# Mixing the relation bases: 15 steps of 128 rows with a built selection matrix, against 16 steps of 120 rows with a sliding window

## The chip, the cores and the metric

The kernel runs on one core of a Trainium2 chip. Its time is the device time of the whole program, in microseconds (us); a lower time is better. Three runs of the kernel before gave 5085.19, 5089.71 and 5092.02 us, median 5089.71.

## What is computed

A graph network with 10000 nodes of 512 features and 5000 edges, four stages one after the other: a relational graph network of two layers, a mixture-of-experts feed-forward, a second graph network of four layers, and a quantized feed-forward. The change touches only the preparation of the weights of the first stage:

```python
def rgcn_gate_layer(x, row, col, edge_type, basis, att, gate_w, root, bias):
    H = x.shape[1]
    w = jnp.einsum('rb,bio->rio', att, basis)      # 2 relations, 30 bases, 512 x 512
    x_j = x[col]
    msgs = []
    for r in range(NUM_RELATIONS):
        gate = jax.nn.sigmoid(x_j @ gate_w[r, :, 0])
        msgs.append(gate[:, None] * x_j @ w[r])
    msg = jnp.where((edge_type == 0)[:, None], msgs[0], msgs[1])
    agg = jax.ops.segment_sum(msg, row, num_segments=x.shape[0])
    return agg + x @ root + bias
h = jax.nn.relu(rgcn_gate_layer(x, row, col, edge_type, basis1, att1, gate_w1, root1, bias1))
out = rgcn_gate_layer(h, row, col, edge_type, basis2, att2, gate_w2, root2, bias2)
```

Each of the two layers has a basis of 30 x 512 x 512 floats (31.5 MB) and weighs it with a 2 x 30 matrix `att`. All of it is in the same precision before and after the change.

## The kernel before, in words

The program is a row of phases with a barrier between them. The first, `front_phase` (called the front here; its tiles have names that begin with `order_`), does three things at a time: it ranks the edges by their two node numbers (a sort by counting, with one-hot matrices on TensorE), it normalizes the rows of x (40 groups of 256 rows, read to `x`, written to `normed`), and it mixes the bases. The rest of the program uses what it left in memory.

The mixing works in blocks. A block is 64 input rows of the weights (`SIDE`), for both relations: 128 output rows. There are 8 blocks for each of the two layers, 16 in all. A block sums over 64 x 30 = 1920 basis rows of 512 floats, which the host has laid out in the order (input row, base), so that they fall in 15 pieces (`SHARE`) of 128 rows. Each piece is one matmul, a term: the 128 x 512 piece of the basis (`ba_t`) streams, and the weight is a 128 x 128 piece of `spread`, which has att in the columns of the input row that a basis row belongs to, and zero elsewhere. `spread` differs for each of the 15 pieces. VectorE (DVE) makes it at the start for both layers: a row number divided by 30 and rounded (`row_of`), a comparison with a column count, and four products with `share`, the att values spread over 128 partitions by the host. Each float32 matmul is two rows of the trace.

SyncE (SP) loads the basis in units of 5 pieces, 128 partitions x 5 x 512 floats, into a ring of five (`RING`, `UNIT`). The semaphore `cb` rises after each unit's last term, and the load of unit i waits for unit i - 5 to be used. Between them SP loads the groups of x, four tiles deep, each waiting until the group four before has been normalized. All of it is one queue, in the order in which SP issues it: six index loads, the two `share` loads, three units, the two rows of all edge keys broadcast to 128 partitions (`row_i`), a row of zeros, two units, then for each of 40 turns one group of x and one or two units.

TensorE (PE) does block 0, the 80 matmuls of the histogram (they need the one-hot tiles of DVE), block 1, and then 40 turns: two small matmuls and two transposes for the ranks, the look-up of the turn before, and five or six terms. After a block's last term ScalarE (ACT) copies the result to `c_hi` (`block_high`), DVE subtracts (`block_low`), and ACT's queue stores both. ACT's queue stores normed as well. GpSimd (POOL) makes the reciprocal roots and scatters the edge table; when all scatters have landed, SP reads the table back, and the closing steps end the phase.

The last two phases matter for one comparison. They work with tiles of 125 rows, and `two_parts` cuts each transfer in one of 120 partitions and one of 5. In the last phase (`quant_`) a tile is 4 x 125 rows, six tiles are loaded ahead (`x`), and later each turn of the loop stores one and loads one. In the phase before it, skip rows are read to `hT` and results stored from there, one tile of 125 rows per transfer, each row in two halves.

Of the kernel before, what the change touches and what calls it, by code (L numbers as in the profile page):

```python
# [230 lines left out]
SHARE = SIDE * BASES // P  # L231
assert SHARE * P == SIDE * BASES
# [3 lines left out]
def front_phase(core, ed, cst, src, dst, kind, weight, rows_in, normed, networks, combined):  # L236

# [12 lines left out]
             "att ix0 ix1 ix2 one0 spr0 spr1 ba0 ba1 ba2 ba3 ba4 cb chi clo cs0 cs1 sw0 sw1")  # L250
    with core.phase("order", names) as (s, sbuf, psum):
# [34 lines left out]
        RING, UNIT = 5, 5  # L286
        UNITS = SHARE // UNIT
        assert UNITS * UNIT == SHARE
        ba_t = [sbuf(f"basis{q}", [P, UNIT, D]) for q in range(RING)]
        spread = [sbuf(f"spread{n}", [P, SHARE, P]) for n in range(2)]  # L290
        share = [sbuf(f"share{n}", [P, RELATIONS, SHARE]) for n in range(2)]
        row_of = sbuf("row_of", [P, SHARE])
        c_hi, c_lo = [sbuf(f"c_hi{q}", [P, D], F32R) for q in range(2)], [sbuf(f"c_lo{q}", [P, D], F32R) for q in range(2)]
        ba, cs = [s[f"ba{q}"] for q in range(RING)], [s["cs0"], s["cs1"]]
# [19 lines left out]
        with nc.Block() as block:  # L314
            @block.gpsimd
            def _(eng):
# [4 lines left out]
                eng.iota(row_of[:, :], [[P, SHARE]], base=0, channel_multiplier=1, allow_small_or_imprecise_dtypes=True)  # L321
# [21 lines left out]
            def _(eng):  # L343
# [4 lines left out]
                for n, (_, att) in enumerate(networks):  # L348
                    eng.dma_start(share[n][:, :, :], att).then_inc(s["att"], 16)

                def basis(i):
                    j, u = i // UNITS, i % UNITS
                    wait(eng, s["cb"], i - RING + 1)
                    eng.dma_start(ba_t[i % RING][:, :, :], networks[j // BLOCKS][0][j % BLOCKS, u * UNIT:(u + 1) * UNIT].rearrange("k p o -> p k o")).then_inc(ba[i % RING], 16)
# [5 lines left out]
                units = 2 * BLOCKS * UNITS  # L360
                for i in range(UNITS):
                    basis(i)
                for k in range(KEYS):
                    eng.dma_start(row_i[k][:, 0:E], key_in[k].partition_broadcast(P)).then_inc(s["rows"], 16)
                eng.dma_start(ed.sums[1][ZERO_ROW:SUM_ROWS, :], zeros[:, :]).then_inc(s["zdone"], 16)
                for i in range(UNITS, RING):
                    basis(i)
                for t in range(ET):
                    load(t)
                    for i in range(min(units, RING + units * t // ET), min(units, RING + units * (t + 1) // ET)):  # L370
                        basis(i)
# [2163 lines left out]
```

## Time and profile before

| | us |
|---|---|
| median of three runs | 5089.71 |
| the profiled execution, its own time | 5089.71 |
| its span in the profile | 5087.8 |
| PE busy in the span | 4280.2 (84%) |
| DVE busy | 2971.1 (58%) |
| ACT busy | 1977.8 (39%) |
| POOL busy | 1244.1 (24%) |

The span is the time between the first and the last instruction of the profiled execution. Busy time overlaps between engines. The front fills the first 340 us; its last steps can be seen until 339 us, and the first instructions of the next phase begin at 340.7 us. DMA share in the rows below is the busy share of the 16 DMA engines together; a full queue reads a little over 1. PEclk is the clock granted to TensorE, 1 being 2.4 GHz. In a row of the timeline the first number is the start, the second how long the row lasts from its first to its last instruction, x how many instructions are merged, and in brackets how long the engine had been idle and what ended it.

### The profile page before, as it was taken

The page shows a single profiled execution, that of the slowest core. Times are in us where ns is not written, and L with a number is a line of the kernel's source. Part 1 is how long each engine was busy: PE and PEld are TensorE (multiplying, and loading weights), DVE is VectorE, ACT ScalarE, POOL GpSimd, SP SyncE. Part 2 cuts the span into 40 slices and gives each one's busy share as a digit, 9 for nine tenths or more (in the row PEclk, how much of TensorE's full clock was granted, in tenths as well). Part 3 has the DMA queues.
Part 4 walks back from the last instruction along what each step waited for, and adds up shares of the span by engine and source line. Part 5 has one row for each costly group of instructions (what it writes and reads, how often), then busy time and mean ns, then how long its engine had stood idle before and what let it go on. Part 6 is the DMA issues. An engine that isn't in the chain of part 4 may idle for free. (4 is left out here: it accounts for less than half of the span.)

```text
span 5087.8 us, 66969 instructions
## 1 busy us (share of the span) xinstructions
PE 4280.2 (84%) x22721; PEld 3458.8 (68%) x22721; DVE 2971.1 (58%) x6272; ACT 1977.8 (39%) x3360; POOL 1244.1 (24%) x1188
## 2 busy tenths in 40 slices
PE   7859979699997728850898988989889898898967
PEld 4438868587786616640598866988569884897855
DVE  5557734476786666538555445554455445556877
ACT  1212223222345503310433754347533575334556
POOL 2431123111440016753332013310233103230010
PEclk9979989899998856655699986999779996899965
DMA  9972257521998716759753246532555226554676
GB/s 352 400 256 75 73 195 249 186 76 65 373 406 288 238 41 123 132 100 340 227 162 109 95 155 198 162 101 94 183 181 162 89 92 219 163 161 122 185 182 186
DMA packets 509568, 915.22 MB, mean 180 GB/s; under 512 B 104859, under 2 KB 145419, under 8 KB 508515
## 3 DMA queue, kind: packets, MB, share of 16 engines
q1 hardware_dynamic: 318335, 552.97, 32.1%
q0 software_dynamic: 110592, 227.24, 16.4%
q10 hardware_dynamic: 80376, 131.59, 7.4%
q8 instruction: 152, 2.49, 0.2%
q14 instruction: 113, 0.93, 0.1%
HBM read 587.92 MB, written 322.46 MB: 179 GB/s over the span
## 5 line engine op out<-in xcount | busy, mean ns | idle before, releaser
L706 PE MATMUL hidden_O<-hidden_xh,layer_hi 128*128 128x256 f32 (+1 forms) x2560 | 729.7, 285 | 0.1
L707 PE MATMUL hidden_O<-hidden_xh,layer_lo 128*128 128x256 f32 (+1 forms) x2560 | 717.8, 280 | 0.0
L708 PE MATMUL hidden_O<-hidden_xl,layer_hi 128*128 128x256 f32 (+1 forms) x2560 | 717.7, 280 | 0.0
L706 PE MATMUL output_O<-layer_hi,output_hh 128*128 128x512 f32 (+1 forms) x1268 | 504.2, 398 | 58.1 <-DVE output_hl L1992 42.8
L1871 POOL DMA_INDIRECT hidden_agg<-edge_sums,edge_where x316 | 339.9, 1076 | 757.3 <-DVE hidden_xin L1918 605.8
L1902 ACT ACTIVATE hT<-hidden_O,hidden_b 128x256 f32<-128x256 f32 (+1 forms) x640 | 248.5, 471 | 660.1 <-PE hidden_O L708 660.1
L708 PE MATMUL output_O<-layer_lo,output_hh 128*128 128x512 f32 (+1 forms) x1268 | 503.3, 397 | 0.0
L707 PE MATMUL output_O<-layer_hi,output_hl 128*128 128x512 f32 (+1 forms) x1268 | 503.2, 397 | 0.0
L706 PEld LDWEIGHTS hidden_O<-hidden_xh,layer_hi 128*128 128x128 f32 x2560 | 485.4, 190 | 1.6 <-DVE hidden_xl L1079 1.4
L707 PEld LDWEIGHTS hidden_O<-hidden_xh,layer_lo 128*128 128x128 f32 x2560 | 486.2, 190 | 0.0
L708 PEld LDWEIGHTS hidden_O<-hidden_xl,layer_hi 128*128 128x128 f32 x2560 | 484.5, 189 | 0.0
L1924 DVE BATCH_NORM_STATS2 h_stats<-hT 128x6 f32<-128x256 f32 (+1 forms) x640 | 221.1, 408 | 448.6 <-ACT hT L1902 448.6
L1774 POOL DMA_INDIRECT message_x<-g,edge_partner x160 | 174.4, 1090 | 818.0 <-issue 729.1
L1998 DVE TENSOR_TENSOR output_y<-output_O,output_b2t 128x1024 f32<-128x1024 f32 x120 | 145.3, 1211 | 382.9 <-PE output_O L708 382.9
L706 PEld LDWEIGHTS output_O<-layer_hi,output_hh 128*128 128x128 f32 (+1 forms) x1268 | 238.0, 188 | 117.9 <-issue 57.4
L1816 PE MATMUL message_X<-message_attr_terms,message_edge_terms 5*128 5x512 f32 x160 | 125.2, 787 | 191.1 <-DMA message_attr_terms<-edge_attr_rows 186.6
L707 PEld LDWEIGHTS output_O<-layer_hi,output_hl 128*128 128x128 f32 (+1 forms) x1268 | 238.1, 188 | 59.8
L708 PEld LDWEIGHTS output_O<-layer_lo,output_hh 128*128 128x128 f32 (+1 forms) x1268 | 237.7, 187 | 60.0
L706 PE MATMUL root_O<-root_hi,root_xh 128*128 128x512 f32 (+1 forms) x632 | 254.6, 403 | 0.0
L580 PE MATMUL order_cb_ps<-order_basis,order_spread 128*128 128x512 f32 x480 | 229.9, 628 | 29.0 <-DMA order_basis<-in_L_gnn_basis 24.7
L706 PE MATMUL relation_B<-w_hi,relation_pth 128*128 128x512 f32 x640 | 253.6, 396 | 0.0
L707 PE MATMUL relation_B<-w_hi,relation_ptl 128*128 128x512 f32 x640 | 253.6, 396 | 0.0
(393 smaller groups left out, 9878.4 us busy)
## 6 DMA issues: line engine op xcount, KB each, us to landing
hidden_xin<-g SPq DMA_DIRECT2D x156, 512.0 KB
order_basis<-in_L_gnn_basis SPq DMA_DIRECT2D x48, 1280.0 KB
g<-output_y SPq DMA_DIRECT2D x117, 512.0 KB
edge_sums<-message_res SPq DMA_DIRECT2D x160, 256.0 KB
edge_sums<-relation_res SPq DMA_DIRECT2D x80, 256.0 KB
order_x<-in_x SPq DMA_DIRECT2D x39, 512.0 KB
normed<-order_y ACTq DMA_DIRECT2D x39, 512.0 KB
root_xin<-normed SPq DMA_DIRECT2D x39, 512.0 KB
```

The lines of the kernel that those rows point to most:

```text
L580: m = eng.matmul(cb_ps[j % 2][:, :], spread[n][:, k, :], ba_t[i % RING][:, k % UNIT, :], start=k == 0, stop=k == SHARE - 1)
L706: eng.matmul(out, a_hi, b_hi, start=start, stop=False)
L707: eng.matmul(out, a_lo, b_hi, start=False, stop=False)
L708: return eng.matmul(out, a_hi, b_lo, start=False, stop=stop)
L1774: eng.indirect_dma_start(x[t % R][:, :], None, table, bass.IndirectOffsetOnAxis(ap=ed.partner[1][:, t:t + 1], axis=0)).then_inc(ga[t % R], 16)
L1816: eng.matmul(X[t % 2][:, :], edge_terms[:, t * P:(t + 1) * P], attr_terms[:, :], start=True, stop=True).then_inc(s["E"], 1)
L1871: eng.indirect_dma_start(agg[j % R][0:n, :], None, ed.sums[1], bass.IndirectOffsetOnAxis(ap=ed.where[1][0:n, c:c + 1], axis=0)).then_inc(g ...
L1902: m = eng.activation(hT[:, o, at(g)], O[g % 2][:, o, 0:width_of(last(g))], ACT.Identity, bias=b1t[:, o:o + 1])
L1924: m = eng.bn_stats(stats[:, o, g, :], hT[:, o, at(g)])
L1998: eng.tensor_tensor(part(y[q], last), part(O[q], last), b2t[0:n, :].unsqueeze(1).to_broadcast([n, k, D]), ALU.add).then_inc(s["add"], 1)
```

## The change

The sum over 1920 basis rows is cut in another way. The host lays out the basis rows in the order (group of four input rows, base, input row in the group), so a piece has 4 x 30 = 120 rows and a block has 16 pieces. In that order the weight matrix of piece k is that of piece 0 moved by four columns: `spread` becomes one strip per layer of 120 x 188 floats, zero but for att in eight columns, and piece k reads the 128 columns from 60 - 4k on. The strip is zeroed by POOL (`memset`) ahead of the semaphore on which SP starts, and filled by SP with 8 loads per layer of 30 single floats, one for each relation and each place in the group; DVE's part is gone, and with it `share` and `row_of`.

The basis is loaded in halves of a block, 120 partitions x 8 x 512 floats, into a ring of four, each waiting until the whole block two before is used; `cb` now rises once per block. The broadcast key rows and the zeros are issued ahead of the first basis load. The number of PE's terms goes from 240 to 256. Everything else of the program is as it was.

```diff
--- before.py
+++ after.py
@@ -228,13 +228,12 @@
 
 
 SIDE = 64
-SHARE = SIDE * BASES // P
-assert SHARE * P == SIDE * BASES
+SHARE = SIDE // 4
+BASIS_ROWS = 4 * BASES
 BLOCKS = D // SIDE
 
 
 def front_phase(core, ed, cst, src, dst, kind, weight, rows_in, normed, networks, combined):
-
 
 
 
@@ -247,7 +246,7 @@
     names = ("ld0 ld1 ld2 ld3 st0 st1 stats aggr var rstd nb norm "
              "ints rows hilo hot hist histc scan off base put "
              "count turned ohT look val rank made zdone tab fin1 wide place heads lasts merged "
-             "att ix0 ix1 ix2 one0 spr0 spr1 ba0 ba1 ba2 ba3 ba4 cb chi clo cs0 cs1 sw0 sw1")
+             "att0 att1 ba0 ba1 ba2 ba3 cb chi clo cs0 cs1 sw0 sw1")
     with core.phase("order", names) as (s, sbuf, psum):
         load_i = sbuf("load_i", [P, 5, ET], I32)
         col = sbuf("col", [P, 5, ET])
@@ -283,15 +282,11 @@
         mv = [sbuf(f"mv{q}", [P, TILES, 2]) for q in range(W)]
         rs, ng, nb = ([sbuf(f"{n}{q}", [P, TILES]) for q in range(W)] for n in ("rs", "ng", "nb"))
         ld, st = [s[f"ld{q}"] for q in range(W)], [s[f"st{q}"] for q in range(2)]
-        RING, UNIT = 5, 5
-        UNITS = SHARE // UNIT
-        assert UNITS * UNIT == SHARE
-        ba_t = [sbuf(f"basis{q}", [P, UNIT, D]) for q in range(RING)]
-        spread = [sbuf(f"spread{n}", [P, SHARE, P]) for n in range(2)]
-        share = [sbuf(f"share{n}", [P, RELATIONS, SHARE]) for n in range(2)]
-        row_of = sbuf("row_of", [P, SHARE])
+        HALF = SHARE // 2
+        ba_t = [sbuf(f"basis{q}", [BASIS_ROWS, HALF, D]) for q in range(W)]
+        spread = [sbuf(f"spread{n}", [BASIS_ROWS, P + SIDE - 4]) for n in range(2)]
         c_hi, c_lo = [sbuf(f"c_hi{q}", [P, D], F32R) for q in range(2)], [sbuf(f"c_lo{q}", [P, D], F32R) for q in range(2)]
-        ba, cs = [s[f"ba{q}"] for q in range(RING)], [s["cs0"], s["cs1"]]
+        ba, cs = [s[f"ba{q}"] for q in range(W)], [s["cs0"], s["cs1"]]
         ct_ps = [psum(f"ct_ps{q}", [HI, D]) for q in range(2)]
         c_ps = [a[:, 0:KEYS * P].rearrange("a (k p) -> a k p", k=KEYS) for a in ct_ps]
         turn_ps = [a[:, KEYS * P:KEYS * P * 3 // 2].bitcast(BF16).rearrange("a (k p) -> a k p", k=KEYS) for a in ct_ps]
@@ -318,7 +313,8 @@
                 eng.memset(load_i[:, 2, :], RELATIONS)
                 eng.memset(load_i[:, 3:5, :], 0)
                 eng.memset(wt[:, :], 0.0)
-                eng.iota(row_of[:, :], [[P, SHARE]], base=0, channel_multiplier=1, allow_small_or_imprecise_dtypes=True)
+                for n in range(2):
+                    eng.memset(spread[n][:, :], 0.0)
                 for k in range(KEYS):
                     eng.memset(row_i[k][:, E:EP], PAD_NODE)
                 eng.memset(ones[:, :], 1.0)
@@ -346,28 +342,30 @@
                     eng.dma_start(load_i[0:USED, j, :], a.rearrange("(p t) -> p t", t=ET)).then_inc(s["ints"], 16)
                 eng.dma_start(wt[0:USED, :], weight.rearrange("(p t) one -> p (t one)", t=ET)).then_inc(s["ints"], 16)
                 for n, (_, att) in enumerate(networks):
-                    eng.dma_start(share[n][:, :, :], att).then_inc(s["att"], 16)
+                    for r in range(RELATIONS):
+                        for quarter in range(4):
+                            at = SIDE - 4 + r * SIDE + quarter
+                            eng.dma_start(spread[n][quarter:BASIS_ROWS:4, at:at + 1], att[r].rearrange("(b one) -> b one", one=1),
+                                          allow_slow_non_contiguous=True).then_inc(s[f"att{n}"], 16)
+                for k in range(KEYS):
+                    eng.dma_start(row_i[k][:, 0:E], key_in[k].partition_broadcast(P)).then_inc(s["rows"], 16)
+                eng.dma_start(ed.sums[1][ZERO_ROW:SUM_ROWS, :], zeros[:, :]).then_inc(s["zdone"], 16)
 
                 def basis(i):
-                    j, u = i // UNITS, i % UNITS
-                    wait(eng, s["cb"], i - RING + 1)
-                    eng.dma_start(ba_t[i % RING][:, :, :], networks[j // BLOCKS][0][j % BLOCKS, u * UNIT:(u + 1) * UNIT].rearrange("k p o -> p k o")).then_inc(ba[i % RING], 16)
+                    n, b, half = i // (2 * BLOCKS), i // 2 % BLOCKS, i % 2
+                    wait(eng, s["cb"], (i - W) // 2 + 1 if i >= W else 0)
+                    eng.dma_start(ba_t[i % W][:, :, :], networks[n][0][b, half * HALF:(half + 1) * HALF].rearrange("k p o -> p k o")).then_inc(ba[i % W], 16)
 
                 def load(g):
                     q = g % W
                     wait(eng, s["norm"], g - W + 1)
                     eng.dma_start(part(x[q], last(g)), rows(rows_in, g, last(g))).then_inc(ld[q], 16)
-                units = 2 * BLOCKS * UNITS
-                for i in range(UNITS):
-                    basis(i)
-                for k in range(KEYS):
-                    eng.dma_start(row_i[k][:, 0:E], key_in[k].partition_broadcast(P)).then_inc(s["rows"], 16)
-                eng.dma_start(ed.sums[1][ZERO_ROW:SUM_ROWS, :], zeros[:, :]).then_inc(s["zdone"], 16)
-                for i in range(UNITS, RING):
+                halves = 2 * 2 * BLOCKS
+                for i in range(W):
                     basis(i)
                 for t in range(ET):
                     load(t)
-                    for i in range(min(units, RING + units * t // ET), min(units, RING + units * (t + 1) // ET)):
+                    for i in range(min(halves, W + halves * t // ET), min(halves, W + halves * (t + 1) // ET)):
                         basis(i)
 
                 for k in range(KEYS):
@@ -399,7 +397,7 @@
 
                 def block_high(b):
                     q = b % 2
-                    eng.wait_ge(s["cb"], (b + 1) * UNITS)
+                    eng.wait_ge(s["cb"], b + 1)
                     wait(eng, cs[q], b // 2 * 32)
                     eng.activation(c_hi[q][:, :], cb_ps[q][:, :], ACT.Copy).then_inc(s["chi"], 1)
 
@@ -422,23 +420,6 @@
 
             @block.vector
             def _(eng):
-                eng.wait_ge(s["made"], 1)
-                eng.tensor_scalar(row_of[:, :], row_of[:, :], 1.0 / BASES, 0.5 / BASES - 0.5, ALU.mult, ALU.add).then_inc(s["ix0"], 1)
-                eng.wait_ge(s["ix0"], 1)
-                eng.tensor_scalar(row_of[:, :], row_of[:, :], MAGIC, None, ALU.add).then_inc(s["ix1"], 1)
-                eng.wait_ge(s["ix1"], 1)
-                eng.tensor_scalar(row_of[:, :], row_of[:, :], MAGIC, None, ALU.subtract).then_inc(s["ix2"], 1)
-                eng.wait_ge(s["ix2"], 1)
-                full = [P, SHARE, SIDE]
-                own_row = spread[1][:, :, 0:SIDE]
-                eng.tensor_tensor(own_row, cst.iota[:, 0:SIDE].unsqueeze(1).to_broadcast(full), row_of[:, :].unsqueeze(2).to_broadcast(full),
-                                  ALU.is_equal).then_inc(s["one0"], 1)
-                eng.wait_ge(s["one0"], 1)
-                eng.wait_ge(s["att"], 32)
-                for n, r in ((0, 0), (0, 1), (1, 1), (1, 0)):
-                    m = eng.tensor_tensor(spread[n][:, :, r * SIDE:(r + 1) * SIDE], own_row, share[n][:, r, :].unsqueeze(2).to_broadcast(full), ALU.mult)
-                    if (n, r) in ((0, 1), (1, 0)):
-                        m.then_inc(s[f"spr{n}"], 1)
                 eng.wait_ge(s["ints"], 96)
                 eng.tensor_copy(col[:, :, :], load_i[:, :, :])
                 for k in range(KEYS):
@@ -569,17 +550,18 @@
             @block.tensor
             def _(eng):
                 def term(n, b, k):
-                    j = n * BLOCKS + b
-                    i = j * UNITS + k // UNIT
-                    if k % UNIT == 0:
-                        eng.wait_ge(ba[i % RING], (i // RING + 1) * 16)
+                    j, half = n * BLOCKS + b, k // HALF
+                    if k % HALF == 0:
+                        i = 2 * j + half
+                        eng.wait_ge(ba[i % W], (i // W + 1) * 16)
                     if k == 0:
                         if b == 0:
-                            eng.wait_ge(s[f"spr{n}"], 1)
+                            eng.wait_ge(s[f"att{n}"], 16 * RELATIONS * 4)
                         wait(eng, s["clo"], j - 1)
-                    m = eng.matmul(cb_ps[j % 2][:, :], spread[n][:, k, :], ba_t[i % RING][:, k % UNIT, :],
+                    at = SIDE - 4 - 4 * k
+                    m = eng.matmul(cb_ps[j % 2][:, :], spread[n][:, at:at + P], ba_t[(2 * j + half) % W][:, k % HALF, :],
                                    start=k == 0, stop=k == SHARE - 1)
-                    if k % UNIT == UNIT - 1:
+                    if k == SHARE - 1:
                         m.then_inc(s["cb"], 1)
 
                 for n, b, k in terms[0:SHARE]:
@@ -2509,7 +2491,6 @@
     L0_ffn_b2 L0_ffn_sw1 L0_ffn_sb1 L0_ffn_sw2 L0_ffn_sb2 L1_gnn_eps L1_gnn_We L1_gnn_be L1_gnn_W1 L1_gnn_b1
     L1_gnn_gamma L1_gnn_beta L1_gnn_W2 L1_gnn_b2 L1_ffn_w_up L1_ffn_w_down""".split()
 _BASES = ("L0_gnn_basis1", "L0_gnn_basis2")
-_SHARES = ("L0_gnn_att1", "L0_gnn_att2")
 
 
 def kernel(**inputs):
@@ -2522,9 +2503,7 @@
     for name in _INS:
         v = np.asarray(inputs[name])
         if name in _BASES:
-            v = v.reshape(BASES, BLOCKS, SIDE, D).transpose(1, 2, 0, 3).reshape(BLOCKS, SHARE, P, D)
-        if name in _SHARES:
-            v = np.tile(v, (1, SIDE)).reshape(RELATIONS, SHARE, P).transpose(2, 0, 1)
+            v = v.reshape(BASES, BLOCKS, SHARE, 4, D).transpose(1, 2, 0, 3, 4).reshape(BLOCKS, SHARE, BASIS_ROWS, D)
         v = np.ascontiguousarray(v)
         arrays[f"in_{name}"] = v
         args[name] = nc.dram_tensor(f"in_{name}", v.shape, mybir.dt.from_np(v.dtype), kind="ExternalInput").ap()
```

SP's queue at the start of the front, before. An `x` behind a row is how often it follows itself; `order_load_i` and `order_wt` are the index loads, `order_share` the att values, `edge_sums` the zeros.

```order
L347 DMA order_wt<-in_edge_weight 125x40
L349 DMA order_share<-in_L_gnn_att 128x30 x2
L354 DMA order_basis<-in_L_gnn_basis 128x5x512 x3
L364 DMA order_row_i<-in_src 128x5000
L364 DMA order_row_i<-in_dst 128x5000
L365 DMA edge_sums<-order_zeros 1x512
L354 DMA order_basis<-in_L_gnn_basis 128x5x512 x2
L359 DMA order_x<-in_x 128x2x512
L354 DMA order_basis<-in_L_gnn_basis 128x5x512
```

The same place after the change:

```order
L343 DMA order_wt<-in_edge_weight 125x40
L348 DMA order_spread<-in_L_gnn_att 30x1 x16
L351 DMA order_row_i<-in_src 128x5000
L351 DMA order_row_i<-in_dst 128x5000
L352 DMA edge_sums<-order_zeros 1x512
L357 DMA order_basis<-in_L_gnn_basis 120x8x512 x4
L362 DMA order_x<-in_x 128x2x512 x2
L357 DMA order_basis<-in_L_gnn_basis 120x8x512
```

Sixteen small loads stand where two were, the key rows have moved ahead of the basis, and a basis load has 120 x 8 rows of 2 KB where it had 128 x 5.

PE's queue at the start of the front, before (`order_cb_ps` is a block's sum, `order_th_ps` the histogram), and under it after the change:

```order
L580 MATMUL order_cb_ps<-order_basis,order_spread 128x512 x15
L590 MATMUL order_th_ps<-order_hot_lo,order_hot_hi 80x128 x80
L580 MATMUL order_cb_ps<-order_basis,order_spread 128x512 x15
L596 MATMUL order_wm_ps<-order_incl,cst_after 80x1 x2
L602 MATMUL order_ct_ps<-order_hot_lo,order_hot_hi 80x128 x2
```

```order
L562 MATMUL order_cb_ps<-order_basis,order_spread 128x512 x16
L572 MATMUL order_th_ps<-order_hot_lo,order_hot_hi 80x128 x80
L562 MATMUL order_cb_ps<-order_basis,order_spread 128x512 x16
L578 MATMUL order_wm_ps<-order_incl,cst_after 80x1 x2
L584 MATMUL order_ct_ps<-order_hot_lo,order_hot_hi 80x128 x2
```

A block has one term more, and the order is otherwise the same.

## Rows read from the trace of the kernel before

**Rows 1.** The page, section 2: the span in 40 slices of 127 us.

```profile
DMA  9972257521998716759753246532555226554676
GB/s 352 400 256 75 73 195 249 186 76 65 373 406 288 238 41 123 132 100 340 227 162 109 95 155 198 162 101 94 183 181 162 89 92 219 163 161 122 185 182 186
```

**Rows 2.** Windows of the front: length, busy us per engine, clock, DMA share, GB/s.

```profile
120.00:180.00 60.00, 54.08 (x176) 25.76 (x175) 38.19 (x169) 16.98 (x23) 27.32 (x38) 0.97 1.05 400
...
20.00:290.00 270.00, 228.98 (x787) 115.27 (x786) 153.38 (x611) 59.40 (x81) 97.14 (x135) 0.93 1.03 386
...
290.00:340.00 50.00, 32.03 (x108) 16.91 (x106) 29.15 (x136) 10.20 (x14) 20.51 (x26) 0.82 0.54 192
```

**Rows 3.** DMA issues of the front (0 to 340 us), size of each.

```profile
order_basis<-in_L_gnn_basis SPq DMA_DIRECT2D x48, 1280.0 KB
order_x<-in_x SPq DMA_DIRECT2D x39, 512.0 KB
normed<-order_y ACTq DMA_DIRECT2D x39, 512.0 KB
...
order_row_i<-in_dst SPq DMA_DIRECT2D x1, 2500.0 KB, 21.2
```

**Rows 4.** Waits in the front: who for whom, total us, times, longest.

```profile
PE order_l_ps L615 <- DVE order_junk L484: 28.3, 8, 6.9
PE order_cb_ps L580 <- DMA order_basis<-in_L_gnn_basis: 24.7, 7, 13.9
...
DVE order_bn L158 <- DMA order_x<-in_x: 48.8, 16, 7.8
```

**Rows 5.** Timeline, the end of the front: DVE, PE, SP.

```profile
297.67 1.29 DVE L158 BATCH_NORM_STATS2 order_bn<-order_x 128x6 f32<-128x512 f32 x2 [7.63 <-DMA order_x<-in_x]
...
308.54 4.46 PE L580 MATMUL order_cb_ps<-order_basis,order_spread 128*128 128x512 f32 x10
...
313.56 4.46 PE L580 MATMUL order_cb_ps<-order_basis,order_spread 128*128 128x512 f32 x10
...
323.73 0.61 PE L615 MATMUL order_l_ps<-order_place,order_ohT 80*128 80x128 f32 x4
...
330.60 0.68 SPq L376 DMA_DIRECT2D order_tabT<-edge_table  x2
```

**Rows 6.** Timeline, SP's queue at the start.

```profile
6.39 0.34 SPq L347 DMA_DIRECT2D order_wt<-in_edge_weight  x1
6.78 0.84 SPq L349 DMA_DIRECT2D order_share<-in_L_gnn_att  x2
7.66 1.56 SPq L354 DMA_DIRECT2D order_basis<-in_L_gnn_basis  x3
9.27 2.24 SPq L364 DMA_DIRECT2D order_row_i<-in_src  x1
```

**Rows 7.** Timeline, PE and DVE at the start.

```profile
13.90 15.45 PE L580 MATMUL order_cb_ps<-order_basis,order_spread 128*128 128x512 f32 x30 [13.90 <-DMA order_basis<-in_L_gnn_basis]
32.36 6.21 PE L590 MATMUL order_th_ps<-order_hot_lo,order_hot_hi 128*80 128x128 bf16 x80 [3.01 <-DVE order_hot_lo L455]
...
9.12 4.36 DVE L439 TENSOR_TENSOR order_spread<-order_spread,order_share 128x960 f32<-128x960 f32 x4 [2.85 <-DMA order_share<-in_L_gnn_att]
13.40 0.26 DVE L443 CAST order_col<-order_load_i 128x200 f32<-128x200 int32 x1
```

**Rows 8.** Windows of the last two phases, columns as in rows 2.

```profile
4872.00:4896.00 24.00, 8.42 (x48) 6.96 (x48) 12.18 (x27) 14.13 (x24) 9.40 (x2) 0.50 0.98 197
4920.00:5040.00 120.00, 100.78 (x512) 71.81 (x512) 102.72 (x244) 91.98 (x180) 0.00 (x0) 0.56 0.78 219
4660.00:4860.00 200.00, 196.87 (x854) 157.62 (x852) 174.18 (x255) 105.50 (x170) 0.00 (x0) 1.00 0.66 186
```

**Rows 9.** Timeline, ACT in the last phase, waiting for loads.

```profile
4880.43 2.93 ACT L2355 ACTIVATE quant_nr<-quant_x,quant_nb,quant_rs 125x512 f32<-125x512 f32 x4 [2.82 <-DMA quant_x<-x]
...
4886.16 1.52 ACT L2355 ACTIVATE quant_nr<-quant_x,quant_nb,quant_rs 125x512 f32<-125x512 f32 x2 [2.09 <-DMA quant_x<-x]
```

## The prediction, made before the changed kernel had run

> **What bounds the kernel now.** The change touches one stage, the front, which runs from the start to 340 us of a 5087.8 us span. I read the slices of the page first, to see what the front is short of. The DMA digits stand at 9 in the first two slices, and the data rate there is 352 and 400 GB/s, the most of the first five [rows 1]. The table by windows says the same more sharply: from 20 to 290 us the DMA share is 1.03, at 386 GB/s, while TensorE (PE) is busy for 229 of 270 us; from 290 us on the share is only 0.54 [rows 2]. A share at or a little over 1 is 16 engines that never rest.
>
> Next, who waits for whom. VectorE (DVE) waits 48.8 us in 16 places for rows of x, PE waits 24.7 us for basis pieces, and PE's other wait, 28.3 us for `order_junk`, stands behind DVE, which was itself waiting for x [rows 4]. So the waits of both engines lead back to the DMA queue. At the end of the stage DVE gets its last late x tile at 297.67 us after an idle time of 7.63 us; then everything is loaded, and four turns of PE, 5.02 us apart (308.54, 313.56), bring it to 323.73; SP goes on at 330.60 [rows 5]. The stage is thus: bytes of DMA until about 298 us, and a tail of PE's turns and DVE's closing work. A transfer that gets slower shows at full price; PE work gets free cover of about 40 us in 270.
>
> **The change, part by part.** (a) The basis transfers. Before, 48 of 1280 KB, 128 partitions each [rows 3]; after, 32 of 1920 KB, 120 partitions each. The bytes stay: 48 x 1.311 MB = 62.9 MB. They are over half of what moves in the front (39 loads of x and 39 stores of normed are 512 KB each, two key rows 2500 KB each [rows 3]). At the 386 GB/s of now the basis alone takes 163 us of queue time. What rate does a 120-partition transfer get? The front shows none, but the end of the kernel does, since its tiles have 125 rows and are split into 120 and 5. Three rows bound it [rows 8]. The loads of the last phase that are issued as one backlog (six of 960 KB, nothing else in flight) keep a share of 0.98 and yet move 197 GB/s; the share says that they fill 15 engines, not 16, since the front's full queue reads 1.05 from 120 to 180 us, at 400 GB/s [rows 2] (0.98/1.05 is 15/16), and that their slowness isn't idleness. ScalarE's two waits there agree: one tile (1.02 MB with its last 5 rows) is there at 4880.43 and the next at 4886.16, that is 179 GB/s [rows 9]. Later in that phase, loads mixed with stores, 219 GB/s at a share of 0.78; filled up to 0.98 that would be 275. And 240 KB pieces of 120 partitions in the phase before, 186 GB/s at 0.66, or 276 filled up. The small or mixed transfers are quick and the backlogged loads slow. The front is between the two: it is backlogged all the time, mostly with the loads in question, but x and normed, with 128 partitions, run among them.
>
> At 275 GB/s the basis takes 229 us, 66 more than now; at 197 GB/s it takes 319 us, 156 more. I take the middle, +111 us, since neither row is nearer; both ends stay in the range. What could hide it? Only the time in which the queue rests now, and from 20 to 290 us there is none.
>
> The Trainium skill (DMA: Bandwidth & Descriptors, Queues, rings and completion order / Why a DMA increments its semaphore by 16) says that the number of engines is the largest one up to 16 that divides the slowest dimension, so 15 for 120; the share of 0.98 against 1.05 agrees. The same skill (SBUF — State Buffer, Door 1: The DMA port swizzle) says that what counts is how many of 16 ports the partitions reach, and 120 reach all; by these two together the loss would be one engine in sixteen and the time some 5107 us, and the row with 197 GB/s speaks against it. That result stands below as a rival.
>
> (b) SP's queue ahead of the first basis piece. Before, two loads of the shares take 0.88 us of SP (6.78 to 7.66) [rows 6]. After, 16 loads of 30 single elements. A small load takes 0.39 us of SP from start to start (6.39 to 6.78) [rows 6]; 16 of them are 6.2 us, 5.4 more. A bigger one (the 2500 KB row) took 2.24 us, which 30 elements will not. They carry next to nothing, so the queue rests meanwhile: +5.4 us, in full.
>
> (c) The two key rows and the zeros now go ahead of all basis pieces; before, three pieces went first. The queue is as full as before, so the order costs it nothing. PE is what suffers: its first term, at 13.90 us now [rows 7], waits for 5.4 us of SP and for 5.1 MB of key rows (13 us at 386 GB/s), and starts at about 33 us. Before turn 0 PE also needs all four halves, 7.9 MB, which at 235 GB/s arrive some 34 us after the key rows. PE cannot be ahead of the queue there, and it isn't now; this is no separate term.
>
> (d) DVE loses the making of `spread`: four steps, 2.85 us of waiting and 4.36 us for four products, so that its one-hot work may begin some 4 us or more sooner than 13.40 us [rows 7]. Its reader, the 80 histogram products at 32.36 us, waits 3.01 us for it now, but afterwards stands behind block 0, which is not done before 40 us. Worth nothing.
>
> (e) PE gets 256 terms for 240, 16 more. Five terms take 4.46 us [rows 5], so 0.89 us each; whether 120 rows for 128 make one shorter the trace doesn't show, 0.84 us being the least if they do in proportion. That is +14.3 us of PE work, under waits for the queue in all but the four turns of the tail: there a turn has 5.6 terms for 5.25, +0.3 us each, +1.2 us together.
>
> (f) The ring holds 32 terms in four halves for 25 in five pieces, but is freed by block (16 terms), not by 5 terms. While the queue is the limit, at least one half is still under way when a block ends, so it does not run dry; if it did, the price would be up to one half's time, 5 to 10 us once per block. I take 0. ScalarE's and DVE's block steps stay where they were.
>
> Sum: 111 + 5.4 + 1.2 = 117.6 us on the profiled execution's own 5089.71 us, which is also the median of the three runs: 5207 us. With the ends for (a), 5162 and 5252 us.
>
> **Rivals.** *Case B, one engine in sixteen.* The 120-partition loads run at full rate on 15 engines. Then 163 us become 174, +10.9, with (b) and (e): 5107 us (5099 to 5125). For it: the 276 GB/s of small pieces are no worse than that of mixed ones, and may be their own overhead. Against: 197 GB/s in the only full backlog.
>
> *Case C, PE takes over.* PE's start is 20 us later than now and its work 14.3 us longer, and if the queue keeps to case B and the cover is thinner than 40 us, both stand in the time: 5089.7 + 20 + 14.3 = 5124 us. For it: PE is busy for 85% of the stage. Against: its idle time sits where the queue keeps it.
>
> *Case D, not slower.* The queue takes the basis on 15 engines without loss: the engines share a common limit of some 390 GB/s that 15 fill too, and the 5.4 us of small loads fall beside the key rows, while the 3.0 us at the histogram go: 5087 us (5080 to 5099). It decides if the rate in full windows stays above 385 GB/s. For it: the rate now is flat at 386 over 270 us, as a common limit would make it. Against: rows 8 throughout. To fall by more than 0.2% it would need a gain that no row shows, since neither bytes nor tail shrink.
>
> **How the numbers follow.** The slow backlog of (a): 0.65. B: 0.17. C: 0.08. D: 0.10, of which 0.04 below 5079.5. The time is that of the first, 5207 us, and its own range is 5162 to 5252. The whole range goes down to 5100, to take in B and C, and up to 5262, ten beyond the slow end, for the block-wise release of (f); outside are D and the little above. A change of less than 0.2%, about 10 us, can't be told from none here: faster 0.04, same 0.07, slower 0.89.
>
> **What would show it.** In the profile after: basis issues of 1920 KB; in the windows from 40 us to the end of basis traffic a DMA share near 1 with 230 to 300 GB/s, for 386 now (B: about 375; D: over 385); the basis wait of PE grown from 24.7 to over 100 us, and with it the granted clock below 0.93; the front longer by 117 us, all later phases unchanged. PE's first term at 30 to 36 us, SP's first basis issue at about 16 us. If the share falls well below 0.9 while PE waits, the block-wise release is what costs; if PE is busy throughout, C. The prediction is wrong if the rate of the basis loads holds above 350 GB/s, for then only the small terms are left.

## The result and the profile after

The changed kernel takes 5249.75 us (median of four runs, 5245.81 to 5255.48) against 5090.86 us (5085.19 to 5104.73): ratio 1.0309, 95% interval [1.0286, 1.0333], which is 157 us more, 146 to 170 (the two medians are 159 us apart). I had forecast 5207 us, with 5162 to 5252 for the likeliest case. The sign, the slow basis transfers and the range held; the time came out 2 us inside the slow end, which is partly luck, as told below.

The windows of the front after the change; the columns are length, busy time of PE, weight load, DVE, ACT and POOL, granted clock, DMA share and GB/s:

```profile
20.00:60.00 40.00, 13.30 (x25) 5.71 (x26) 8.16 (x12) 0.00 (x0) 0.00 (x0) 1.00 0.93 251
60.00:120.00 60.00, 46.16 (x189) 23.32 (x188) 16.18 (x58) 6.90 (x10) 7.93 (x12) 0.88 1.00 244
120.00:180.00 60.00, 45.25 (x133) 21.48 (x131) 24.33 (x106) 9.47 (x14) 17.56 (x24) 0.84 1.01 269
180.00:240.00 60.00, 40.39 (x116) 19.14 (x117) 24.85 (x107) 9.50 (x14) 17.04 (x24) 0.87 1.01 278
240.00:300.00 60.00, 46.39 (x122) 21.79 (x122) 23.07 (x103) 11.38 (x16) 18.16 (x25) 0.81 1.01 279
300.00:360.00 60.00, 41.40 (x125) 20.32 (x123) 23.89 (x104) 12.42 (x17) 17.62 (x24) 0.89 0.99 291
360.00:420.00 60.00, 34.24 (x86) 16.93 (x87) 20.05 (x87) 8.19 (x11) 14.70 (x20) 0.74 0.90 212
420.00:490.00 70.00, 45.16 (x127) 22.28 (x125) 30.24 (x140) 11.72 (x16) 22.96 (x31) 0.80 0.67 189
```

From 60 to 360 us the queue is as full as it can be with these loads, and moves 244 to 291 GB/s where it moved 386 [rows 2]. That is the picture of part (a) of the prediction: a full share at some two thirds of the rate. A finer cut is the view by queue, 60 to 300 us in 40 parts of 6 us:

```profile
DMA  9999999999999999999999999999999999999999
GB/s 204 195 242 217 212 219 328 320 289 214 286 365 202 297 190 210 330 324 238 250 310 377 217 284 215 300 352 239 294 195 241 385 263 280 215 314 360 213 212 307
```

18 of the parts are at 190 to 220 GB/s, 9 at 320 to 385, the others between. The low ones are at the rate of the last phase's backlog [rows 8], the high ones near that of 128 partitions. The same view tells which traffic is which. It lists, for each queue, packets (2 KB nearly all, one row of 512 floats), MB, and the time that they took as a share of 16 engines' span; q1 is SP's queue (the loads), q10 ScalarE's (the stores of 128 partitions). First 60 to 90 us, where the rate is 214 GB/s, then 124 to 130 us, where it is 382:

```profile
q1 hardware_dynamic: 3204, 6.40, 99.4%
```

```profile
q10 hardware_dynamic: 612, 1.16, 51.0%
q1 hardware_dynamic: 586, 1.13, 49.1%
```

In the slow stretch hardly anything but loads moves, mostly basis, and a packet holds its engine for 149 ns (99.4% of 16 engines' 30 us over 3204 packets). In the quick one half of the packets are stores, and loads and stores take 80 ns each. Over 60 to 300 us a packet of the loads took 129 ns and one of the stores 84. The view doesn't say which loads the quick stretch holds; two loads of x, 1.05 of its 1.13 MB, would fit. So the loads slow down in the stretches with basis traffic, and the stores hardly (80 to 84 ns).

The waits of the front, who for whom, total, times, longest:

```profile
PE order_cb_ps L562 <- DMA order_basis<-in_L_gnn_basis: 92.7, 16, 46.0
PE order_l_ps L597 <- DVE order_junk L465: 81.8, 18, 14.0
```

PE waits 92.7 us for the basis, from 24.7, and 81.8 us for DVE behind late x tiles, from 28.3 [rows 4]. The start and the end, from the timeline:

```profile
6.68 0.34 SPq L343 DMA_DIRECT2D order_wt<-in_edge_weight  x1
7.07 13.24 SPq L348 DMA_DIRECT2D order_spread<-in_L_gnn_att  x16
20.35 0.56 SPq L351 DMA_DIRECT2D order_row_i<-in_src  x1
...
21.75 27.55 SPq L357 DMA_DIRECT2D order_basis<-in_L_gnn_basis  x4
...
45.99 9.52 PE L562 MATMUL order_cb_ps<-order_basis,order_spread 120*128 120x512 f32 x16 [45.99 <-DMA order_basis<-in_L_gnn_basis]
...
493.24 0.68 SPq L374 DMA_DIRECT2D order_tabT<-edge_table  x2
```

The 16 att loads take 13.24 us of SP, 0.83 us each, so the bulk begins at 20.35 us and PE's first term at 45.99 us (7.66 and 13.90 before [rows 6, 7]). SP reads the table back at 493.24 us, from 330.60 [rows 5], so the front is 162.6 us longer. The profiled execution took 5258 us, some 9 us above the median; its span is 168.8 us longer than that of before, and the 6 us beyond the front lie in later phases.

### The profile page after: what moved, and what is told of

Its sections match the earlier page's. It is cut to its first block and busy times, and to the rows that moved or that the text cites. A ratio compares the mean times of both kernels' runs of the same rounds, so it can differ in the third digit from the quotient of the medians.

```text
span 5256.6 us, 67023 instructions
## 1 busy us (share of the span) xinstructions
PE 4330.0 (82%) x22753; PEld 3477.4 (66%) x22753; DVE 2964.0 (56%) x6264; ACT 1977.9 (38%) x3360; POOL 1241.7 (24%) x1189
## 5 line engine op out<-in xcount | busy, mean ns | idle before, releaser
L562 PE MATMUL order_cb_ps<-order_basis,order_spread 120*128 120x512 f32 x512 | 274.1, 689 | 92.8 <-DMA order_basis<-in_L_gnn_basis 92.7
L562 PEld LDWEIGHTS order_cb_ps<-order_basis,order_spread 120*128 120x128 f32 x512 | 109.8, 224 | 225.4 <-issue 121.9
```

Source lines behind the costliest of these rows:

```text
L562: m = eng.matmul(cb_ps[j % 2][:, :], spread[n][:, at:at + P], ba_t[(2 * j + half) % W][:, k % HALF, :], start=k == 0, stop=k == SHARE - 1)
```

## The experiments

Three theories. A: the partition count. 120 partitions go to the engines in shares that make these stand in each other's way (the second half of this is the mechanism, and is looked at apart from the count). B: the spacing of the pieces in memory (245,760 bytes, from 262,144). C: all that surrounds the loads, the ring released by blocks, the order, the small loads. All ratios are to runs of the kernel before on the same chip; 0.01 is 51 us.

The runs were spread over several chips, on which the kernel before had medians of 5090.64 to 5098.84 us, so across rows the ratios compare better than the medians. e3 and e4 have two executions each (5175.73 and 5203.56 us, 5192.13 and 5210.33); what they cost is clear of the noise, what they differ by is not. The last column is the start of the row `order_tabT<-edge_table` in the timeline of each run's one profiled execution, 330.60 us before: it marks the end of the front. What came after it took 4747 to 4771 us in these executions (4757 before), so that column, though each number in it is of one execution, leaves out a spread that the whole times have in them.

| run | what differs | median us | ratio, 95% interval | table read back, us |
|---|---|---|---|---|
| the change | | 5249.75 | 1.0309 [1.0286, 1.0333] | 493.24 |
| e1_wide | change, 128 partitions per basis load | 5141.65 | 1.0095 [1.0077, 1.0114] | 377.24 |
| e9_wide_order | e1, two basis halves ahead of the key rows | 5129.99 | 1.0074 [1.0057, 1.0091] | 369.62 |
| e10_wide_few_att | e1, 2 att loads for 16 | 5125.67 | 1.0065 [1.0047, 1.0083] | 366.44 |
| e7_wide_order_act | e9, att loads on ScalarE's queue | 5116.42 | 1.0050 [1.0033, 1.0066] | 357.71 |
| e11_wide_order_act_half | e7, ring released by halves | 5101.25 | 1.0022 [1.0011, 1.0033] | 345.06 |
| e13_rest_undone_120 | as e11, but 120 partitions | 5219.85 | 1.0242 [1.0217, 1.0267] | 461.85 |
| e2_before_120_8 | before, loads cut 120 + 8 | 5240.92 | 1.0286 [1.0269, 1.0304] | 477.59 |
| e3_before_112_16 | before, loads cut 112 + 16 | 5189.64 | 1.0184 [1.0146, 1.0223] | 430.68 |
| e4_before_64_64 | before, loads cut 64 + 64 | 5201.23 | 1.0207 [1.0177, 1.0237] | 429.70 |
| e8_last_phase_wide | before, last phase loads 128 partitions | 5086.80 | 0.9985 [0.9976, 0.9994] | 329.12 |
| e12_both_early | e8, basis first, small loads on ScalarE's queue | 5114.62 | 1.0041 [1.0027, 1.0055] | 359.57 |

### The partition count, from both sides

e1_wide leaves the change as it is, source rows and spacing too, and only lets each load run on into the next piece's first 8 rows; these meet zeros in the strip.

```diff
-ba_t = [sbuf(f"basis{q}", [BASIS_ROWS, HALF, D]) for q in range(W)]
+ba_t = [sbuf(f"basis{q}", [P, HALF, D]) for q in range(W)]
 ...
-eng.dma_start(ba_t[i % W][:, :, :], networks[n][0][b, half * HALF:(half + 1) * HALF].rearrange("k p o -> p k o")).then_inc(ba[i % W], 16)
+v = networks[n][0]
+rows_in_order = bass.AP(v.tensor, v.offset + (b * SHARE + half * HALF) * BASIS_ROWS * D, [[D, P], [BASIS_ROWS * D, HALF], [1, D]])
+eng.dma_start(ba_t[i % W][:, :, :], rows_in_order).then_inc(ba[i % W], 16)
 ...
```

> The changed kernel, but each basis load covers 128 partitions (8 rows more per piece, read from the rows that follow in memory, against zeros in the strip): the source rows and their spacing stay as in the change, only the number of partitions differs; the result is the same. Theory A (the partition count: 120 partitions are dealt to 15 engines in a way that makes them stand in each other's way): the rate in the front's windows goes back to 380 to 400 GB/s, 6.7% more bytes cost 11 us, SP's later start some 10, so about 5112 us (5100 to 5125). Theory B (the spacing of 245,760 bytes between the pieces in memory): the rate stays at 210 to 290 GB/s, 5250 us or more. Theory C (the ring that is freed by blocks, the order, the small loads): 5230 to 5260 us.

Measured 5141.65 us: 108 us less than the change, although it moves 6.7% more basis bytes. The window in the middle of its front:

```profile
120.00:180.00 60.00, 54.63 (x182) 27.06 (x183) 36.54 (x158) 15.46 (x21) 25.81 (x36) 0.97 1.05 400
```

400 GB/s at a share of 1.05, as before the change [rows 2]. A packet of the loads takes 84 ns in it (77.0% of 16 engines' 60 us, 8827 packets), where it took 129 in the change. Theory B is out: the spacing is that of the change. C alone is out as the main cause, but 5141.65 is 30 us above what A expected, so it holds a part; see below.

e2_before_120_8 puts the count alone into the kernel before.

```diff
-eng.dma_start(ba_t[i % RING][:, :, :], networks[j // BLOCKS][0][j % BLOCKS, u * UNIT:(u + 1) * UNIT].rearrange("k p o -> p k o")).then_inc(ba[i % RING], 16)
+piece = networks[j // BLOCKS][0][j % BLOCKS, u * UNIT:(u + 1) * UNIT].rearrange("k p o -> p k o")
+for a, z in ((0, 120), (120, 128)):
+    eng.dma_start(ba_t[i % RING][a:z, :, :], piece[a:z]).then_inc(ba[i % RING], 16)
 ...
-        eng.wait_ge(ba[i % RING], (i // RING + 1) * 16)
+        eng.wait_ge(ba[i % RING], (i // RING + 1) * 32)
```

> The kernel before, with nothing changed but that each basis load of 128 partitions is issued as one of 120 and one of 8. Theory A: the basis goes at 200 to 280 GB/s and the time is 5180 to 5245 us. Theories B and C: 5090 us, at most 10 more for 48 extra issues and one engine in sixteen.

Measured 5240.92 us, ratio 1.0286. Its windows:

```profile
60.00:120.00 60.00, 41.92 (x109) 18.73 (x108) 16.62 (x59) 7.27 (x10) 7.94 (x12) 0.86 1.01 243
...
180.00:240.00 60.00, 41.37 (x112) 18.56 (x113) 21.02 (x90) 10.31 (x14) 15.61 (x21) 0.86 1.01 266
```

The old layout, ring, order and selection matrix, and yet the rates of the change. Cutting 8 partitions off each load costs 146 us (147 in the front). That the partition count is the cause holds from both sides.

### What about 120 partitions is slow

e3_before_112_16 and e4_before_64_64 use the same edit with other cuts: (0, 112), (112, 128) and (0, 64), (64, 128).

> The kernel before, each basis load issued as one of 112 partitions and one of 16; 16 divides both, so all 16 engines carry both. Theory A in its form 'shares of 7 or 8 partitions do not line up with something behind the engines': slow again, 5150 to 5245 us, DMA share near 1.05. In its form 'what hurts is that only 15 engines work': the speed of before, 5085 to 5100 us.

> The kernel before, each basis load issued as two of 64 partitions, 4 for each of 16 engines. By the Trainium skill (SBUF — State Buffer, Door 1: The DMA port swizzle) 64 partitions reach half of the ports; if one load after the other is held to that, the basis runs at about 200 GB/s and the time is 5200 to 5250 us. If engines that are out of step use both halves at once, 5090 to 5150 us. Theories B and C: 5090 us.

One window of each, first 112 + 16, then 64 + 64:

```profile
120.00:180.00 60.00, 42.78 (x126) 20.06 (x126) 27.58 (x121) 13.34 (x18) 20.49 (x28) 0.89 1.06 288
```

```profile
120.00:180.00 60.00, 46.65 (x129) 21.95 (x130) 27.39 (x120) 10.90 (x15) 19.06 (x27) 0.83 1.06 282
```

The share is 1.06 in both: with these cuts all 16 engines are at work (120 partitions read 1.01), and still only 282 to 288 GB/s move. So it isn't the missing sixteenth engine. An engine keeps on being busy and moves less per unit of time: over 60 to 300 us a packet of the loads takes 122 ns in both runs and 135 in e2, for 85 before, while one of the stores takes 82 to 84 ns, for 79. That is what contention behind the engines would look like, in the loads and not in the stores beside them. The Trainium skill (DMA: Bandwidth & Descriptors, The descriptor swizzle; SBUF — State Buffer, Door 1: The DMA port swizzle) says that in a transfer of 128 partitions each engine has one of 16 ports for itself, and that partitions 32 apart are on the same port. With shares of 8 consecutive partitions, engines four apart would be on the same port at the same time, in pairs, and half of the ports would idle; 197 GB/s in a pure backlog [rows 8] and 190 to 220 in the low parts above are about half of 400 and agree. That the shares are consecutive is my reading; no run shows which engine serves which partition. Another assignment of partitions to engines also changes which rows of memory are read at the same time, and no run parts the two; so the mechanism stays a reading. What the runs show: 120, 120 + 8, 112 + 16 and 64 + 64 are all slow, 128 is not. In e3 and e4 the cut into two loads comes along with the count, and no run cuts a load of 128 partitions into two of 128. Mere size is not it, though: the 64-partition loads have 640 KB, more than the 512 KB of a load of x, and those run among the basis loads of before at 400 GB/s in all [rows 2, 3].

For 64 + 64 I had 5200 to 5250 us if each load is held to its half of the ports, and 5090 to 5150 if engines out of step use both halves. 5201.23 us is the quick end of the first. 112 + 16 came out in the slow branch too.

### The rest of the 157 us

Four runs start from e1_wide and repair one more thing each.

In e9 `basis(0)` and `basis(1)` stand ahead of the `row_i` loads, the others behind them. In e10 14 of the 16 att columns are left out and stay zero, so its weights are not the reference's. e7 is e9 with the loop over att moved from SP's block to ScalarE's. e11 is e7 with a finer release:

```diff
# e10
-for quarter in range(4):
+for quarter in range(1 - r):
...
# e11
-wait(eng, s["cb"], (i - W) // 2 + 1 if i >= W else 0)
+wait(eng, s["cb"], i - W + 1)
...
-    eng.wait_ge(s["cb"], b + 1)
+    eng.wait_ge(s["cb"], (b + 1) * 2)
...
-if k == SHARE - 1:
+if k % HALF == HALF - 1:
     m.then_inc(s["cb"], 1)
```

> e1_wide with the order of the kernel before: the first two basis halves ahead of the key rows. Bulk traffic starts where it did (20.4 us), PE's first term at some 30 us for 41. In e1_wide the DMA share was 0.83 and 0.86 in the windows to 120 us, so the queue ran dry there. If PE's late start caused that (blocks come free late, so loads are issued late), this regains 5 to 12 us: about 5133 us. If the order costs nothing, as I predicted, 5142 us within 4.

> e1_wide with 2 att loads instead of 16 (14 of the 16 columns of the strips stay zero, so the mixed weights are not the reference's). If the time of SP's small loads stands in the total one for one: they took 13.24 us for 16, so 11.6 us less, 5130 us. If it is covered: 5142 us.

> e1_wide with the order of before and all 16 att loads issued by ScalarE's queue, which has nothing to do there; the result is the same. SP's first basis load then starts at about 7.5 us, as before. Left of the change are 6.7% more basis bytes (+11 us), 16 more terms and the block-wise ring: 5105 to 5120 us.

> e7_wide_order_act, and each half of the ring is released as soon as its eight terms are done, not with its block. If the block-wise release lets the queue run dry (I took 0 for it), 5 to 15 us less than e7 and a DMA share over 1.0 in all windows from 60 to 300 us; if not, the time of e7 within 4 us.

By the medians e9 gives back 12 us, e10 16, e7 14 over e9 and e11 another 15; by the ratios 11, 15, 12 and 14; in the front 8, 11, 12 and 13. The intervals of neighbours overlap or touch, so no single step is clear from the whole times; the front, of one execution each, shows them all. The whole way from e1 to e11, 1.0095 to 1.0022, is clear. The windows of e1_wide show where the time was; under them one of e9, one of e7 and one of e11:

```profile
60.00:120.00 60.00, 50.77 (x174) 24.91 (x172) 23.71 (x92) 9.38 (x13) 13.79 (x20) 0.94 0.86 307
...
240.00:300.00 60.00, 46.97 (x141) 22.88 (x140) 29.57 (x131) 13.35 (x18) 21.38 (x30) 0.91 1.00 363
```

```profile
60.00:120.00 60.00, 50.54 (x154) 24.47 (x153) 26.96 (x107) 11.26 (x16) 16.75 (x24) 0.89 0.97 356
```

```profile
240.00:300.00 60.00, 44.66 (x141) 22.77 (x142) 31.26 (x138) 11.70 (x16) 23.50 (x32) 0.90 0.96 345
```

```profile
240.00:300.00 60.00, 52.15 (x169) 25.75 (x170) 32.81 (x142) 15.15 (x21) 25.52 (x34) 0.97 1.05 393
```

At the start of e1_wide the share is 0.86: PE begins at 40.95 us, so the first block comes free late and the loads that wait for it are issued late; the queue runs dry. With the order of before (e9) that window has 0.97 and 356 GB/s. From 240 to 300 us the rate sags because halves wait for whole blocks: e7 has 0.96 and 345 GB/s there, e11, which differs from it in the release alone, 1.05 and 393. In e11 the queue is full from 120 to 300 us (60 to 120 us: 0.96), and the rest against before is 11 us, which is what 6.7% more bytes were to cost (4.2 MB at 386 GB/s, an estimate); in the front it is 14.5 us.

e13_rest_undone_120 asks whether these parts still count while the loads are slow. It is e11 with loads and tiles of 120 partitions.

> The changed kernel with everything repaired but the partition count: the order of before, att loads on ScalarE's queue, release by halves, and still 120 partitions per basis load. e11 with 128 partitions is 5101 us. If the partition count costs 119 us in any surroundings (108 from the change to e1, and 11 for e1's extra bytes), then 5101 - 11 + 119 = 5209 us, 41 less than the change. If the start and the release are covered while the queue is slow, as I had assumed in the prediction for the release, it stays near 5250 less some 10 for the start: 5235 to 5245 us.

Measured 5219.85 us, between the two. Against the change 30 us are back, against e11 it is 119 us (112 by the ratios, 117 in the front; e11's extra bytes come on top, 11 us by the estimate above). Its window from 360 to 420 us, where the share of the change was 0.90:

```profile
360.00:420.00 60.00, 43.70 (x117) 21.36 (x117) 23.82 (x104) 10.31 (x14) 17.62 (x24) 0.81 0.98 265
```

The queue stays fed, at 265 GB/s for 212. So the block-wise release and the late start cost some 30 us even in the slow front, less than the 41 us that they cost with quick loads, and the partition count 123 to 130 with the bytes.

### A version that beats both, and one that doesn't

The same edit made elsewhere: the last phase loads tiles of 125 rows as 120 + 5, in both kernels.

```diff
-x = ring("x", [LT, QT, D], ways=R)
+x = ring("x", [P, QT, D], ways=R)
...
-two_parts(eng, x[g % R][:, :, :], group(rows_in, g), ld[g % R])
+# all but the last group
+wide_rows = bass.AP(rows_in.tensor, rows_in.offset + g * QT * LT * D, [[D, P], [LT * D, QT], [1, D]])
+eng.dma_start(x[g % R][:, :, :], wide_rows).then_inc(ld[g % R], 16)
...
```

> The kernel before with another phase changed: in the last phase, whose tiles have 125 rows, the loads of x cover 128 partitions (3 rows more, not used) in one transfer, instead of 120 and 5; the last tile keeps the two. Theory A (the partition count): the first loads, 197 GB/s now, go at 370 to 400 GB/s, and the waits for them, 31.2 us, shrink by 5 to 10 us: 5080 to 5086 us against 5090. Were the slowness there the memory's, from the row spacing of 256,000 bytes, nothing changes.

Measured 5086.80 us, ratio 0.9985 [0.9976, 0.9994], 3 to 12 us less than before. Its window while the backlog of six loads runs, and ScalarE's waits for them:

```profile
4874.00:4888.00 14.00, 4.64 (x24) 3.87 (x25) 11.18 (x30) 10.34 (x16) 12.10 (x3) 0.50 1.04 387
```

```profile
  DMA quant_x<-x: 23.6, 1
```

While the backlog runs, 387 GB/s at a share of 1.04 for 197 at 0.98 [rows 8], and only one wait for loads is left, 23.6 us, where there were three, 31.2 us. From its first load of x to its end the last phase takes 216.9 us for 221.6. This is the partition count a third time, with other data, another spacing and no change of work.

e12_both_early was to gain at the start as well: SP issues three basis units without waiting for anything, and ScalarE's queue the index and share loads.

> e8_last_phase_wide, and in the front SP issues the first three basis units at once, without waiting for the memsets, while ScalarE's queue issues the index and share loads. The queue is the limit in the front and starts its bulk some 4.5 us earlier, so 3 to 5 us less than e8: about 5079 us. If DVE's one-hot work gets late behind the bulk (its index loads are then in the queue with it), it is equal to e8 or 3 us more.

Measured 5114.62 us, 28 us slower than e8. The timeline tells why:

```profile
3.05 1.59 SPq L348 DMA_DIRECT2D order_basis<-in_L_gnn_basis  x3
...
12.57 14.05 ACTq L412 DMA_DIRECT2D order_share<-in_L_gnn_att  x2
...
37.25 4.37 DVE L440 TENSOR_TENSOR order_spread<-order_spread,order_share 128x960 f32<-128x960 f32 x4 [30.99 <-DMA order_share<-in_L_gnn_att]
39.63 15.57 PE L581 MATMUL order_cb_ps<-order_basis,order_spread 128*128 128x512 f32 x30 [39.63 <-DVE order_spread L440]
```

The bulk began 4.6 us earlier, but the 15 KB share loads then stood behind it, and their two issues alone took 14.05 us for 0.84 [rows 6]. They were there at 37.25 us for 9.12 [rows 7], PE started at 39.63 for 13.90, and the queue, whose ring PE has to free, ran at a share of 0.72 and 0.66 up to 120 us. The edit changes both the order and the engine that issues the small loads; no run parts the two here, but in e7 ScalarE's queue carries small loads that are issued ahead of the bulk or beside its start, and PE starts at 17.14 us. My second branch (3 us more than e8) had the mechanism and missed its size by ten times.

## Why the prediction was right, and where it missed

- What bounds the front, the DMA queue: right. All runs with a lower rate are longer in the front. PE, with 40 to 46 us of work in each full window of 60, did not take over (case C), and the rate did not hold above 385 GB/s (case D).
- (a) The basis transfers, +111 us. e1_wide gives 108 us (116 in the front), with the extra bytes 119; e13 against e11 123 to 130. The middle between the two bounding rows was nearly the price, though I had no better reason for it than that neither was nearer. The rates of 244 to 291 GB/s lie in the 230 to 300 that I named. Case B, one engine in sixteen, is refuted: it priced the count at 10.9 us, where e1_wide gives back 108, and with 112 + 16 the share shows all engines at work, and it is slow all the same.
- (b) The att loads, +5.4 us: wrong by size. I took the 0.39 us of an index load of 125 short rows; a load of 30 single elements took 0.83 us of SP, 13.24 us for 16. In the time that was 11 to 16 us (e10 and e7 over e9, by medians, ratios and the front).
- (c) The order, no term of its own: wrong. I argued that the queue is full either way. It is at first; but PE's first block then comes free late, the fifth half waits for it, and the queue runs dry at 60 to 120 us. e9 prices it at 8 us in the front, 12 by the medians. PE started at 45.99 us, not 33: the att loads were 7 us longer, and the first half came at the slow rate.
- (d) DVE's saved work, nothing, and (e) the 16 more terms, +1.2 us: nothing contradicts them. e11 has both, and differs from before by 11 us, 14.5 in the front, of which its bytes are 11.
- (f) The release by blocks, 0: wrong. I wrote that a half is always under way when a block ends. e11 shows 13 to 15 us for it. Its signature, a falling share while PE waits, begins in the change at 360 us (0.90, for 0.98 in e13).
- The signs: PE waited 92.7 us for the basis, not over 100, since much of its waiting went to DVE behind late x tiles, 81.8 us. The front grew by 162.6 us, not 117. The granted clock fell to 0.81 to 0.89 in the full windows from 60 us on, as named.

By the medians the parts are 108 + 12 + 14 + 15 for what e1, e9, e7 and e11 take back, and 11 that is left, 160 us; mine was 118. That they add up to the whole proves nothing, as each run continues the one before; and with slow loads (e13) the last three are some 30 us together and not 41. The three steps that missed are all on the same side: I priced what the queue has to carry and not what keeps it fed. By e13 the 157 us are some 30 for (b), (c) and (f), where my sum has 5.4, and some 127 for (a). That the time still fell into 5162 to 5252 us is partly luck: that width stood for the rate in (a) alone, and the room that (a) left above it took up the other steps.

## What to carry to other kernels

Where a stage is limited by DMA, ask first how many partitions a load has: 120 of 128 cost nearly as much as half of the bandwidth in a backlog, and reading 8 useless rows more made it whole again. That is this kernel's measure, with rows of 2 KB. A full queue is no cover for a late start or a coarse release if its loads wait for buffers that the late engine has to free. And small loads that an engine's first step needs go ahead of the bulk (e12).

## What was new about the hardware

- The DMA share alone says nothing about the rate: 1.05 went with 400 GB/s for 128 partitions and 1.06 with 282 to 288 for 64 + 64 and 112 + 16, and 1.00 to 1.01 with 244 to 279 for 120. The time that a 2 KB packet holds its engine tells it: 84 to 85 ns at full rate, 149 to 157 where the loads are mostly of 120 partitions and next to no stores run beside them (60 to 90 us; the last phase's backlog [rows 8]: 98.0% of 16 engines' 24 us over 2395 packets).
- The loss is not a fixed one for 120 partitions: 240 KB loads and stores of them would reach 276 GB/s if their share of 0.66 were filled up (an estimate from rows 8), a backlog of 960 KB loads stayed at 197. Which of size, mixture with stores and backlog makes the difference no run shows.
- A load of 30 single elements to every fourth partition took 0.83 us of SP, more than twice a load of 125 rows of 160 bytes (0.34 to 0.39 us [rows 6]).
